# One maximum transpose per unit, give-backs side by side, and another engine for a third part of the expert gather

### Which function is being tuned?

```python
x = x + _L0_xattn_ref(_layernorm(x), ctx_512, ...)   # 16 heads, latent attention over the context
x = x + _L0_attn_ref(_layernorm(x), ...)             # 32 heads, sign-quantized weights
x = x + _L0_ffn_ref(_layernorm(x), ...)              # 32 experts, top 8
x = x + _L1_xattn_ref(_layernorm(x), ctx_512, ...)
x = x + _L1_attn_ref(_layernorm(x), ...)             # retention with decay
x = x + _L1_ffn_ref(_layernorm(x), ...)              # spectral experts and a shared one
```

```python
kv_rope = kv_c * cos[None] + _rotate_half(kv_c) * sin[None]
scores = jnp.einsum('bhsr,bhlr->bhsl', q_r, k_r)
attn = jax.nn.softmax(scores, axis=-1)
ctx_c = jnp.einsum('bhsl,bld->bhsd', attn, kv_rope)
```

```python
probs = jax.nn.softmax(x @ gate_w, axis=-1)
w, sel = jax.lax.top_k(probs, K)
xg = x_pad[t_slot].reshape(E, C, H)
y = jnp.einsum('eci,eih->ech', jax.nn.silu(g) * u, w_down).reshape(E * C, H)
out = jnp.zeros((T + 1, H), x.dtype).at[t_slot].add(w_slot[:, None] * y)
```

### Which lines change?

Three edits. In a unit DVE joins the two partial maxima into the first half of `part_mx` (a maximum of two 128x128 tiles behind `link`), PE transposes that half alone, and the row maximum reads 128 columns. In quads 1 to 5 `give_back(b - 2)` comes ahead of `down_main(a, True)`. At the entry of the experts DVE's scaled maximum comes ahead of its subtraction, ACT's exponential ahead of its two copies of part 1, part 2 of features 0 to 255 moves from POOL to DVE, behind `place(0, 4)`, and POOL no longer makes half and square of `rstd` there. The counts that others wait for are adapted (left out where it is a number alone).

```diff
@@ block.gpsimd
-                if i:
-                    pool.wait_ge(rstd_ready, 2 * i)
-                    if i == 2:
-                        pool.wait_ge(xn_ready, 5)
-                        pool.tensor_scalar(x_scaled, xn[:, 256:512], rstd, None, ALU.mult)
+                if i and i != 2:
+                    pool.wait_ge(rstd_ready, 2 * i - (i > 2))
                     pool.tensor_scalar(half_rstd, rstd, 0.5, None, ALU.mult)
                     pool.tensor_tensor(rstd2, rstd, rstd, ALU.mult).then_inc(rstd_ready, 1)
...
-            pool.wait_ge(rstd_ready, 5)
+            pool.wait_ge(rstd_ready, 4)
+            pool.wait_ge(xn_ready, 5)
+            link(pool.tensor_scalar(x_scaled, xn[:, 256:512], rstd, None, ALU.mult))
             pool.wait_ge(x_part_done, 1)
             pool.tensor_tensor(x_scaled, x_scaled, x_part[0][:, 256:512], ALU.subtract).then_inc(placed_w_done, 1)
-            pool.wait_ge(places_done, 1)
-            pool.wait_ge(x_part_done, 2)
-            pool.tensor_tensor(x_part[2][:, 0:256], xn[:, 0:256], x_part[1][:, 0:256], ALU.subtract).then_inc(placed_w_done, 1)
             pool.wait_ge(placed_w_done, 1)
@@ block.scalar
             xT_copies_and_residual(2)
+            act.wait_ge(rmx_done, 1)
+            act.activation(r_e, ps[:, 0, 0:E0], ACT.Exp, bias=r_mx, scale=rstd).then_inc(rexp_done, 1)
             act.wait_ge(places_done, 1)
             act.activation(x_part[1][:, 0:256], xn[:, 0:256], ACT.Copy).then_inc(x_part_done, 1)
             act.wait_ge(placed_w_done, 1)
             act.activation(x_part[1][:, 256:512], x_scaled, ACT.Copy).then_inc(x_part_done, 1)
-            act.wait_ge(rmx_done, 1)
-            act.activation(r_e, ps[:, 0, 0:E0], ACT.Exp, bias=r_mx, scale=rstd).then_inc(rexp_done, 1)
@@ block.vector
-                dve.tensor_reduce(part_mx[:, P * half:P * half + P],
-                                  ps[:, 2 * (u % 2) + half, :].rearrange("p (j r) -> p r j", j=4), AX.X,
-                                  ALU.max).then_inc(max_done, 1)
+                ins = dve.tensor_reduce(part_mx[:, P * half:P * half + P],
+                                        ps[:, 2 * (u % 2) + half, :].rearrange("p (j r) -> p r j", j=4), AX.X, ALU.max)
+                if half == 0:
+                    ins.then_inc(max_done, 1)
+                else:
+                    link(ins)
+                    dve.tensor_tensor(part_mx[:, 0:P], part_mx[:, 0:P], part_mx[:, P:2 * P], ALU.max).then_inc(max_done, 1)
...
-                dve.tensor_reduce(mx_x[:, u:u + 1], ps[:, 4, 0:2 * P], AX.X, ALU.max, negate=True).then_inc(max_done, 1)
+                dve.tensor_reduce(mx_x[:, u:u + 1], ps[:, 4, 0:P], AX.X, ALU.max, negate=True).then_inc(max_done, 1)
...
             dve.wait_ge(rstd_ready, 4)
+            dve.tensor_scalar(r_mx, top8[:, 0:1], rstd, -1.0, ALU.mult, ALU.mult).then_inc(rmx_done, 1)
             dve.wait_ge(x_part_done, 1)
             dve.scalar_tensor_tensor(xn[:, 0:256], xn[:, 0:256], rstd, x_part[0][:, 0:256], ALU.mult,
                                      ALU.subtract).then_inc(places_done, 1)
-            dve.tensor_scalar(r_mx, top8[:, 0:1], rstd, -1.0, ALU.mult, ALU.mult).then_inc(rmx_done, 1)
...
             place(0, 4)
+            dve.wait_ge(x_part_done, 2)
+            dve.tensor_tensor(x_part[2][:, 0:256], xn[:, 0:256], x_part[1][:, 0:256], ALU.subtract).then_inc(places_done, 1)
             dve.wait_ge(rexp_done, 1)
@@ block.tensor
-                for half in range(2):
-                    ins = pe.transpose(ps[:, 4, P * half:P * half + P], part_mx[:, P * half:P * half + P], ident)
-                ins.then_inc(maxT_ps, 1)
+                pe.transpose(ps[:, 4, 0:P], part_mx[:, 0:P], ident).then_inc(maxT_ps, 1)
...
-                pe.wait_ge(places_done, min(q, 1) + 2)
-                pe.wait_ge(placed_w_done, 2 + half)
+                pe.wait_ge(places_done, min(q, 1) + 3)
+                if half:
+                    pe.wait_ge(placed_w_done, 2)
...
                 if q:
                     give_back(a - 2)
-                down_main(a, True)
                 if 0 < q < quads - 2:
                     give_back(b - 2)
+                down_main(a, True)
```

More of the change, by code:

```diff
@@ L439, in _ @@
             pool.tensor_tensor(x_part[2][:, 256:512], x_scaled, x_part[1][:, 256:512], ALU.subtract).then_inc(placed_w_done, 1)
-            pool.wait_ge(places_done, 3)
+            pool.wait_ge(places_done, 4)
             for q in range(PAIRS // 2):
@@ L652, in _ @@
                         act.wait_ge(ld_e1, 16)
-                        act.wait_ge(placed_w_done, 3)
+                        act.wait_ge(placed_w_done, 2)
                     act.wait_ge(quant_done, 13 + p - 8)
@@ L710, in _ @@
             act.activation(f1_e, ps[:, 0, 0:P], ACT.Exp, bias=r_mx, scale=rstd, accum_out=r_z).then_inc(frexp, 1)
-            act.wait_ge(rstd_ready, 11)
+            act.wait_ge(rstd_ready, 10)
             for n in range(5):
@@ L908, in attention @@
                 centre(1 if a == 0 else 3)
-                dve.wait_ge(rstd_ready, 2 if a == 0 else 6)
+                dve.wait_ge(rstd_ready, 2 if a == 0 else 5)
                 if a == 0:
@@ L1022, in _ @@
             dve.wait_ge(ld_late, late_loads * 16)
-            dve.wait_ge(rstd_ready, 9)
+            dve.wait_ge(rstd_ready, 8)
             sin2 = xpos[:, 1, :].rearrange("p (n two) -> p n two", two=2)
@@ L1088, in _ @@
             link(dve.tensor_reduce(r_mx, ps[:, 0, 0:P], AX.X, ALU.max, negate=True))
-            dve.wait_ge(rstd_ready, 11)
+            dve.wait_ge(rstd_ready, 10)
             dve.tensor_tensor(r_mx, r_mx, rstd, ALU.mult).then_inc(frmx, 1)
@@ L1279, in score_blocks, with partial_max_transpose @@
                         ins.then_inc(s_ps, 1)
-            def partial_max_transposes(u):
+            def partial_max_transpose(u):
                 pe.wait_ge(max_done, 3 * u + 2)
@@ L1345, in _ @@
             context_transposes(3)
-            partial_max_transposes(0)
+            partial_max_transpose(0)
             qrk_products(3, (0,))
@@ L1357, in _ @@
                     score_blocks(u + 1, 0, 3)
-                partial_max_transposes(u)
+                partial_max_transpose(u)
                 if u + 1 < UNITS:
@@ L1586, in hidden_transposes_queued @@
                 else:
-                    pe.wait_ge(placed_w_done, q + 4)
+                    pe.wait_ge(placed_w_done, q + 3)
                     for c in range(2):
```

### What does the profiler show before the change?

One profiled execution on the slowest core, in us unless ns is written; L12 is line 12 of the kernel. 1 busy time (PEld: TensorE's weight loads), 2 busy tenths in 40 slices (PEclk: granted clock), 3 DMA queues, 4 the chain that ended last, 5 costly groups with the idle time before them and its releaser, 6 DMA issues.

```text
span 343.6 us, 5417 instructions
## 1 busy us (share of the span) xinstructions
PE 332.1 (97%) x2195; PEld 220.0 (64%) x2197; DVE 153.4 (45%) x337; ACT 104.7 (30%) x229; POOL 37.3 (11%) x76
## 2 busy tenths in 40 slices
PE   7999999999999999989999999999999999999997
PEld 6888889999988566754444343434356756644465
DVE  2049667777772135744303212212348455753221
ACT  1102225666765002433222123231112175220110
POOL 1012000000000020042000000000028420002110
PEclk9999999999999999999999999999999999999999
DMA  7999999950002500025699999999989940000000
GB/s 263 420 423 446 424 388 440 418 229 2 0 2 78 229 0 2 0 78 230 253 401 365 365 420 360 358 433 361 441 340 423 426 195 1 2 0 0 0 0 32
DMA packets 7944, 79.44 MB, mean 231 GB/s; under 512 B 1008, under 2 KB 1904, under 8 KB 3056
## 3 DMA queue, kind: packets, MB, share of 16 engines
q1 hardware_dynamic: 7920, 79.09, 56.6%
HBM read 78.83 MB, written 0.26 MB: 230 GB/s over the span
## 4 chain that ended last, share of the span: by engine, by line
PE 85%; DMA 6%; DVE 4%; SPq 2%; issue 1%; POOL 1%; ACT 1%; DVEq 0%; POOLq 0%
PE ps L1572 12%; PE ps L1748 9%; PE ps L1302 8%; PE ps L1276 8%; DMA ra<-in_wq 6%; PE ps L1600 5%; PE ps L1619 4%; PE ps L1380 4%; PE ps L1555 3%; PE ps L1670 3%; PE ps L1611 2%; PE ps L1431 2%; PE ps L1190 2%; PE ps L1451 2%; PE ps L1193 2%; PE ps L1774 2%
## 5 line engine op out<-in xcount | busy, mean ns | idle before, releaser
L1572 PE MATMUL ps<-rd,ra 128*64 128x384 f32 x256 | 44.4, 489 | 0.1
L1276 PE MATMUL ps<-rd 128*128 128x128 f32 x256 | 35.9, 276 | 0.1
L1572 PEld LDWEIGHTS ps<-rd,ra 128*64 128x64 f32 x256 | 18.0, 137 | 26.5 <-issue 25.6
L1276 PEld LDWEIGHTS ps<-rd 128*128 128x128 f32 x256 | 32.8, 195 | 0.4 <-DVE rd L789 0.2
L996 DVE SCALAR_TENSOR_TENSOR ra<-ra,ps 128x192 f32<-128x192 f32 x16 | 5.7, 354 | 58.8 <-ACT ra L634 58.8
L1302 PE MATMUL ps<-rd,ra 128*128 128x129 f32 x256 | 31.2, 274 | 0.0
L1302 PEld LDWEIGHTS ps<-rd,ra 128*128 128x128 f32 x256 | 29.8, 191 | 0.0
L634 ACT ACTIVATE ra<-ps 128x192 f32<-128x192 f32 x16 | 5.3, 330 | 63.5 <-PE ps L1572 63.5
L1748 PE MATMUL ps<-rd,xnT 128*128 128x512 f32 x56 | 24.5, 594 | 0.0
L817 DVE TENSOR_REDUCE xn<-ps 128x128 f32<-128x512 f32 x32 | 21.7, 681 | 0.7 <-PE ps L1276 0.7
L412 POOL TENSOR_SCALAR sv<-sv 128x1 f32<-128x1 f32 x6 | 1.5, 247 | 183.5 <-DVE sv L735 129.8
(11 more groups left out here) (306 smaller groups left out, 515.3 us busy)
## 6 DMA issues: line engine op xcount, KB each, us to landing
rd<-in_ring SPq DMA_DIRECT2D x8, 2560.0 KB, 8.9
rd<-in_ring SPq DMA_DIRECT2D x8, 2048.0 KB, 8.4
rd<-in_f1gu SPq DMA_DIRECT2D x8, 1024.0 KB, 13.4
ra<-in_e SPq DMA_DIRECT2D x2, 2562.0 KB, 14.1
rb<-in_b SPq DMA_DIRECT2D x1, 5122.0 KB, 21.7
rb<-in_wb SPq DMA_DIRECT2D x1, 5120.0 KB, 31.9
ra<-in_wr SPq DMA_DIRECT2D x4, 1152.0 KB, 17.4
ra<-in_wq SPq DMA_DIRECT2D x3, 1024.0 KB, 14.6
```

Source lines behind the costliest of these rows:

```text
L1276: ins = pe.matmul(ps[:, 2 * (u % 2) + j // 4, P * (j % 4):P * (j % 4) + P], kvT[:, u % 2, P * j:P * j + P], rows, start=True, stop=True)
L1572: ins = pe.matmul(ps[CAP * e:CAP * e + CAP, 2 + p % 2, 0:2 * I0].rearrange("p (g n) -> p g n", g=2), moe_xq[q % 2][:, c, CAP * e4:CAP * e4 ...
```

### How fast was the old version?

| | |
|---|---|
| three runs | 345.24, 345.86 and 345.91 us, median 345.86 |
| profiled execution | 345.36 us, of which the profile's span is 343.6 |
| PE busy | 332.1 us, 97% of the span |
| PE weight loads | 220.0 us, 64% |
| DVE, ACT, POOL busy | 153.4 (45%), 104.7 (30%), 37.3 us (11%) |
| granted clock of PE | 9 or more tenths in all 40 slices |
| chain that ended last | PE 85%, DMA 6%, DVE 4% |
| lines on that chain | L1572 12%, L1302 8%, L1276 8%, L1600 5%, L1619 4%, L1555 3% |

### What was predicted before the run?

The prediction took PE, busy in 97% of the span, as the bound. One transpose per unit 1.7, the experts' entry 0.6 and the grouped give-backs 1.7 made 4.0 us less: 341.7 us, range 340.6 to 342.9.

### Faster or slower?

Change in run time: -1.2%.

The changed kernel takes 341.31 us (median of 4 runs, 340.60 to 342.60) against 345.55 us (4 runs, 345.12 to 345.91): a ratio of 0.9882, 95% interval 0.9864 to 0.9901. The forecast was 341.7 us. Measured again beside two other kernels, the ratio was 0.9880 (0.9858 to 0.9902). The profiled execution took 341.62 us, of which 339.6 is span (343.6 before). The granted clock is at its full level (2.4 GHz) in both traces.

The account below looks back on a forecast made before the run.

Parts of the forecast that it names:

- contended case: Experts' entry: VectorE's and GpSimd's operations hold one another up, so the gather starts near 154.5, 0.45 us gained.

Follow-up runs that it names:

- keep_small: The changed kernel with the two one-column operations back on GpSimd, behind its product and ahead of its subtraction; 341.28 us in a single execution.

### What carries over to other kernels?

The releaser that a long wait names may itself have stood in a queue behind something else: follow the engine's queue back to the first operation that was late, since here two one-column operations on GpSimd were worth about twice as much as the moved exponential and third part together. An operation that is moved off a saturated engine onto one with cover is free only where that cover exists, so look at the first and last rounds of a loop separately. Where the start of a run varies by more than an edit is worth, judge the edit by intervals within its own stage of the trace.

### What did the runs show of the hardware?

At the experts' entry, VectorE operations with two SBUF inputs and GpSimd's subtractions exclude each other in both directions, and the one that waits is let in about 0.13 us before the recorded end of the other. The held operation is recorded from its own start, so the hold shows as a longer duration; undisturbed, the four take 0.18 (the 32 columns, L986 of the changed kernel), 0.42 (placement), 0.41 (third part) and 0.67 (subtraction). Start and excess of the held one, against the other's end:

| Kernel | held operation | start + excess | the other's end |
|---|---|---|---|
| before | VectorE 32 columns, L984 | 154.95 + 0.38 = 155.33 | 155.46 |
| changed | VectorE placement, L978 | 152.11 + 0.13 = 152.24 | 152.38 |
| keep_small | VectorE third part, L986 | 151.82 + 0.48 = 152.30 | 152.43 |
| before | GpSimd subtraction, L433 | 153.30 + 0.23 = 153.53 | 153.67 |
| keep_small | GpSimd subtraction, L434 | 151.51 + 0.25 = 151.76 | 151.89 |

The Trainium skill ("SBUF — State Buffer", Who interferes with whom) has the later to issue blocked until the first is done; for these the traces agree but for that 0.13. The prediction's contended case held each operation until the recorded end of the other, which is that much too late each time. With the 0.13, the delay of each operation follows from two starts and one duration.

GpSimd's product of a tensor with a scalar for each row (L430) shows no such hold: in the changed kernel it runs to 151.62, VectorE's subtraction L968, with two SBUF inputs, starts at 151.36 beside it, and takes 0.48, as before. A hold until 0.13 before the product's end would have made that 0.61. So at this place the exclusion is shown for the subtractions, and not for the product.
